# A graph network on one core: scaled tables, one scan direction and a bias product in its four graph convolutions

## The diff under test

The degree factor is split: `dinv[src]` is multiplied into a table when the table is written, so a gathered row needs no factor (layer 3) or only the edge weight (layer 2), and the own row needs none. `dinv[dst]` is positive and is drawn out of the relu: the bias enters as a second product of one row (bias times the root of the degree, K = 1) into the same accumulation, and the factor is applied afterwards, in one step with the residual (`scalar_tensor_tensor`) or with the mask. All four passes scan backwards; the second scan of pass n = 1, which carried the first half of its features from one end of a run to the other, is gone, and pass n = 0 stores that half apart (`t.u1`). Residual rows are stored and read as whole partition runs (2 KB each), the rows of the node lane as four consecutive nodes per partition. The normalisation loses two small steps, the node lane is run with a shorter lag, and the order of the steps on TensorE, ScalarE and VectorE is new. The attention pass writes its result twice, plain and scaled.

```diff
+def node_rows(table, first_row, g):
+
+    return table[bass.ds(first_row + g * GROUP, GROUP), :].rearrange("(p j) f -> p j f", p=P)
...
-        attention_pass(nc, c, e, r, bank, t.x1, t.x2)
-        gcn_pass(nc, c, e, r, bank, 0, t.x2, e.src_at_start, False, t.y1, None, t.x3)
-        gcn_pass(nc, c, e, r, bank, 1, t.y1, e.src_at_end, True, t.x3, t.x2, None)
-        gcn_pass(nc, c, e, r, bank, 2, t.x3, e.src_at_start, False, t.z1, None, out)
-        gcn_pass(nc, c, e, r, bank, 3, t.z1, e.src_at_end, True, out, t.x3, None)
+        attention_pass(nc, c, e, r, bank, t.x1, t.x2, t.x2s)
+        gcn_pass(nc, c, e, r, t, bank, 0, t.x2s, t.y1s, None)
+        gcn_pass(nc, c, e, r, t, bank, 1, t.y1s, None, None)
+        gcn_pass(nc, c, e, r, t, bank, 2, t.x3s, t.z1s, out)
+        gcn_pass(nc, c, e, r, t, bank, 3, t.z1s, None, out)
...
             def _(sp):
...
+                        sp.dma_start(degree[s][:, :], root_degree[bass.ds(at(g) * GROUP, GROUP)].rearrange("(o n) -> o n", o=1))\
+                          .then_inc(S["degree_in"][s], 16)
...
-                        sp.dma_start(tiles(res_rows[s][:, :]), group_rows(residual_table, 0, at(g))).then_inc(S["res_in"][s], 16)
+                        if n == 1:
+                            sp.dma_start(tiles(both[s][:, :])[:, :, 0:HID2], partition_runs(t.u1, at(g))
+                                         .rearrange("p (j f) -> p j f", j=TILES)).then_inc(S["plain_in"][s], 16)
+                        sp.dma_start(res_rows[s][:, :], partition_runs(residual_table, at(g))).then_inc(S["res_in"][s], 16)
...
+                        if weighted:
+                            wait_alone(sp, S["passed"], S["plain_rows"], g + 1)
+                            sp.dma_start(partition_runs(t.u1, at(g)), plain[s][:, :]).then_inc(S["plain_out"][s], 16)
...
+                    if g is not None and n == 1:
+                        s = u
+                        wait_alone(sp, S["passed"], S["normed"], g + 1)
+                        sp.dma_start(partition_runs(t.x3, at(g)), rows[s][:, :]).then_inc(S["res_out"][s], 16)
+                        wait_alone(sp, S["passed"], S["scaled_rows"], g + 1)
+                        sp.dma_start(group_rows(t.x3s, 0, at(g)), tiles(scaled_rows[s][:, :])).then_inc(S["stored"][s], 16)
...
             def _(pool):
...
+                    g = live(i, 6)
+                    if g is not None and n == 0:
+                        s = (u - 6) % 4
+                        wait_alone(pool, S["passed"], S["plain_rows"], g + 1)
...
+                        pool.tensor_tensor(by_tile(rows[s], HID2), by_tile(plain[s], HID2),
+                                           over_features(columns(e.y1_scale, g), HID2), ALU.mult).then_inc(S["rows"], 1)
...
             def _(pe):
                 def step(i, u):
                     g = live(i, 0)
+                    if g is not None and lane:
...
+                        transpose_tiles(pe, nb_x, n_rows[u], c).then_inc(S["n_turned"], 1)
+                    g = live(i, 2)
+                    if g is not None:
...
+                            last = pe.transpose(b_rows[:, j * out_wide:(j + 1) * out_wide],
+                                                y[s][0:out_wide, j * P:(j + 1) * P], c.ident[0:out_wide, 0:out_wide])
+                        last.then_inc(S["y_turned"], 1)
...
+                            transpose_tiles(pe, nb_sum, n_sum[s], c).then_inc(S["n_sum_turned"], 1)
+                    g = live(i, 0)
                     if g is not None:
...
                         if lane:
                             wait_alone(pe, S["passed"], S["n_xT"], g + 1)
...
+                            pe.matmul(nb_hid[0:out_wide, :], c.gcn_w[n][:, :], n_xT[s][:, :], start=True, stop=True)\
+                              .then_inc(S["n_hid"], 1)
...
+                    g = live(i, 1)
+                    if g is not None:
...
+                        pe.matmul(b_product[0:out_wide, :], c.gcn_w[n][:, :], agg[s][0:wide, :], start=True, stop=False)
+                        pe.matmul(b_product[0:out_wide, :], bias_row, degree[m][0:1, :], start=False, stop=True)\
+                          .then_inc(S["product"], 1)
+                    g = live(i, 0)
                     if g is not None and lane:
...
+                        wait_alone(pe, S["passed"], S["n_y1T"], g + 1)
...
+                        pe.matmul(nb_hid2[lane_at2:lane_at2 + out_wide, :], c.gcn_w[n + 1][:, :], n_y[s][0:out_wide, :],
+                                  start=True, stop=True).then_inc(S["n_hid2"], 1)
...
             def _(act):
...
+                        if n == 0:
...
+                            act.copy(plain[s4][:, :], b_rows[:, 0:TILES * HID2]).then_inc(S["plain_rows"], 1)
+                        if n == 1:
...
+                            act.copy(tiles(both[s4][:, :])[:, :, HID2:D], by_tile(b_rows, HID2)).then_inc(S["plain_rows"], 1)
...
+                        if n == 1:
+                            act.wait_ge(S["normed"], g + 1)
...
+                            for j in range(TILES):
+                                of = slice(j * D, (j + 1) * D)
+                                last = act.activation(scaled_rows[s][:, of], rows[s][:, of], ACT.Identity,
+                                                      scale=columns(e.dinv3, g, j))
+                            last.then_inc(S["scaled_rows"], 1)
...
             def _(dve):
                 def step(i, u):
                     g = live(i, 0)
...
+                        from_ = src_rows[u]
+                        if weighted:
...
+                            dve.tensor_tensor(by_tile(src_scaled[s], wide), by_tile(src_rows[u], wide),
+                                              over_features(columns(e.w2, g), wide), ALU.mult).then_inc(S["src_scaled"], 1)
...
+                        dve.tensor_tensor(summed[s][:, :], from_[:, :], own_rows[u][:, :], ALU.add).then_inc(S["summed"], 1)
...
+                            for j in range(TILES):
+                                of = slice(j * D, (j + 1) * D)
+                                last = dve.scalar_tensor_tensor(res[s][:, of], from_[:, of], columns(sum_scale, g, j),
+                                                                res_rows[s][:, of], ALU.mult, ALU.add)
+                            last.then_inc(S["residual"], 1)
...
-                        dve.tensor_tensor(by_tile(own_scaled[s], wide), by_tile(own_rows[u], wide),
-                                          over_features(self_norm[:, cols], wide), ALU.mult).then_inc(S["own_scaled"], 1)
...
-                        dve.tensor_tensor(by_tile(src_scaled[s], wide), by_tile(src_rows[u], wide),
-                                          over_features(norm[:, cols], wide), ALU.mult).then_inc(S["src_scaled"], 1)
...
-                        dve.tensor_tensor_scan(y[s][0:wide, flow], mask[s][0:wide, flow], b_own[0:wide, flow],
-                                               0.0 if begin else y[(s - 1) % 4][0:wide, entry],
-                                               ALU.mult, ALU.add).then_inc(S["own_done"], 1)
...
-                        dve.tensor_tensor(by_tile(rows[s], row_wide), by_tile(b_rows, row_wide),
-                                          over_features(place_mask[:, bass.ds(at(g) * TILES, TILES)], row_wide),
-                                          ALU.mult).then_inc(S["rows"], 1)
...
 def attention_pass
...
+                        for j in range(TILES):
+                            of = slice(j * D, (j + 1) * D)
+                            last = act.activation(x2s_rows[s][:, of], x2_rows[s][:, of], ACT.Identity,
+                                                  scale=e.dinv2[:, bass.ds(at(g) * TILES + j, 1)])
+                        last.then_inc(S["x2s_rows"], 1)
```

More of the change, by code:

```diff
@@ L157, in build @@
         c.gcn_b = [sb(f"gcn_b{n}", [P, 1]) for n in range(4)]
+        c.l2_row, c.l3_row1, c.l3_row2 = (sb(n, [P, D]) for n in ("l2_row", "l3_row1", "l3_row2"))
+        c.eps = sb("eps", [P, 1])
         e = Named()
@@ L908, in edge_scalars @@
         line = [sb(f"line{n}", [QUARTER, 4, P]) for n in range(2)]
-        own = [sb(f"own{n}", [P, COLS]) for n in range(2)]
-        weight, weighted_src = sb("weight", [P, COLS]), sb("weighted_src", [P, COLS])
+        weight, above, below, squared2, squared3 = (sb(n, [P, COLS]) for n in
+                                                    ("weight", "above", "below", "squared2", "squared3"))
         with nc.Block() as block:
@@ L942, in _ @@
                 dve.wait_ge(S["turned"], 1)
-                for n in range(2):
-                    last = dve.tensor_copy(own[n][:, :], bank[n][:, 0:COLS])
+                for n, own in enumerate((e.dinv2, e.dinv3)):
+                    last = dve.tensor_copy(own[:, :], bank[n][:, 0:COLS])
                 link(last)
[L946 to L950, removed]
+                dve.tensor_scalar(above[:, :], e.dinv2[:, :], 0.0, None, ALU.is_gt)
```

(125 more changed lines are left out.)

355 lines of the change are left out of this document (150 added, 205 removed).

## What the kernel has to compute

```python
# layer 2 (weighted edges); layer 3 is the same with weights of 1 and 128 features throughout
src, dst = edges + one self loop per node;  w = edge weights + ones
deg  = segment_sum(w, dst);  dinv = where(deg > 0, rsqrt(deg), 0)
norm = dinv[src] * w * dinv[dst]
conv(h, W, b) = segment_sum((h @ W)[src] * norm, dst) + b
x1 = relu(conv(x, W1, b1))          # layer 2: 128 -> 64 features
x2 = relu(conv(x1, W2, b2))         # layer 2: 64 -> 64
x  = layernorm(x + concat(x1, x2))  # layer 3: x = layernorm(x + x2)
```

## The kernel as it stood

| | before |
|---|---|
| time, median of 3 runs | 9407.92 us (9398.77 to 9410.56) |
| the profiled execution, time / span | 9401.96 us / 9400.2 us |
| TensorE busy | 7196.1 us (77%) |
| VectorE busy | 6318.6 us (67%) |
| ScalarE busy | 4521.3 us (48%) |
| GpSimd busy | 5835.3 us (62%) |
| mean granted TensorE clock | 0.807 of full speed |
| HBM read / written | 737.93 MB / 464.93 MB |

### Profiler output for the unedited kernel

The page is one execution under the profiler, slowest core; times in us unless marked ns, Lnnn a source line. Parts: engine busy times, 40 slices in busy tenths (PEclk is TensorE's granted clock), DMA queues, the critical chain, the costliest instruction groups (busy, mean ns, idle before and its releaser), DMA issues. The chain is left out here.

```text
span 9400.2 us, 136648 instructions
## 1 busy us (share of the span) xinstructions
PE 7196.1 (77%) x25919; PEld 4159.1 (44%) x25919; DVE 6318.6 (67%) x17950; ACT 4521.3 (48%) x9416; POOL 5835.3 (62%) x6504
## 2 busy tenths in 40 slices
PE   4556557999989999999899999978877667753332
PEld 3445553444444444444566666643333334431111
DVE  5777772222244445666799999988888889975554
ACT  3666663444434444555444444447763347742222
POOL 5777777777744444444455555557766556657777
PEclk7666668999999999999776776769985779975555
DMA  3333434555545554555222222228865569963332
GB/s 82 96 96 101 102 97 123 145 147 147 145 142 151 152 153 139 152 153 153 72 59 61 59 61 59 62 71 216 212 174 136 135 168 253 253 174 102 101 102 81
DMA packets 1710442, 1195.09 MB, mean 127 GB/s; under 512 B 311023, under 2 KB 1535212, under 8 KB 1710316
## 3 DMA queue, kind: packets, MB, share of 16 engines
q1 hardware_dynamic: 1554780, 956.15, 35.7%
q0 software_dynamic: 150528, 236.27, 10.7%
q10 hardware_dynamic: 5008, 1.32, 0.1%
HBM read 737.93 MB, written 464.93 MB: 128 GB/s over the span
## 5 line engine op out<-in xcount | busy, mean ns | idle before, releaser
L1427 PE MATMUL bank<-ident,gcn_summed 128*128 128x128 f32 (+1 forms) x1568 | 329.6, 349 | 1102.9 <-DVE gcn_summed L1577 1102.8
L1051 POOL DMA_INDIRECT conv_src_rows<-t_h,conv_at_src x784 | 808.3, 1031 | 305.9 <-issue 190.0
L1394 POOL DMA_INDIRECT gcn_src_rows<-t_x,gcn_at_src x784 | 810.7, 1034 | 238.9 <-issue 191.5
L1527 ACT ACTIVATE gcn_y<-bank,gcn_b 64x512 f32<-64x512 f32 (+1 forms) x392 | 268.4, 685 | 1300.4 <-PE bank L1465 1300.4
L1427 PEld LDWEIGHTS bank<-ident,gcn_summed 128*128 128x128 f32 (+1 forms) x1568 | 204.9, 163 | 1424.4 <-issue 1172.7
L1188 ACT ACTIVATE conv_phi<-bank,phi_b 128x512 f32<-128x512 f32 x588 | 404.0, 687 | 654.7 <-PE bank L1126 654.7
L692 PE MATMUL bank<-wskip,node_x1T 128*128 128x128 f32 x784 | 303.8, 491 | 506.1 <-ACT node_x1T L722 506.1
L1244 DVE SCALAR_TENSOR_TENSOR conv_hT<-bank,proj_b,conv_convT 128x512 f32<-128x512 f32 x98 | 73.6, 751 | 846.3 <-ACT conv_convT L1202 846.3
L1125 PE MATMUL bank<-conv_srcT,w_src 128*128 128x512 f32 x1176 | 606.8, 598 | 5.2 <-ACT conv_srcT L1163 3.9
L1126 PE MATMUL bank<-conv_ownT,w_own 128*128 128x512 f32 x1176 | 603.9, 595 | 0.0
L1110 PE MATMUL bank<-conv_mean,psi_w 128*128 128x512 f32 x1176 | 555.1, 594 | 2.6 <-ACT conv_convT L1202 2.6
(11 more groups left out here) (317 smaller groups left out, 20379.5 us busy)
## 6 DMA issues: line engine op xcount, KB each, us to landing
conv_inv<-inv_count SPq DMA_DIRECT2D x294, 256.0 KB
t_h<-node_h_rows SPq DMA_DIRECT2D x196, 256.0 KB
t_x<-node_x_rows SPq DMA_DIRECT2D x196, 256.0 KB, 3.7
t_h<-conv_rows SPq DMA_DIRECT2D x196, 256.0 KB
gcn_own_rows<-t_x SPq DMA_DIRECT2D x196, 256.0 KB
gcn_n_rows<-t_x SPq DMA_DIRECT2D x196, 256.0 KB
gcn_res_rows<-t_x SPq DMA_DIRECT2D x196, 256.0 KB, 3.6
node_x_rows<-x SPq DMA_DIRECT2D x98, 256.0 KB
```

The costliest lines, as they stand in the source:

```text
L1051: pool.indirect_dma_start(rows_[:, j * D:(j + 1) * D], None, table[:, :], bass.IndirectOffsetOnAxis(ap=index[:, j:j + 1], axis=0))\
L1394: pool.indirect_dma_start(src_rows[s][:, j * wide:(j + 1) * wide], None, table[:, :], bass.IndirectOffsetOnAxis(ap=at_src[u8][:, j:j + 1], ...
L1427: last = pe.transpose(b_agg[0:wide, j * P:(j + 1) * P], summed[s][:, j * wide:(j + 1) * wide], c.ident[:, :])
```

## Forecast, written ahead of the run

It took VectorE to bind the second pass, DMA and VectorE the third, GpSimd nearly the first and fully the fourth. Savings of 88, 70, 30 and 0 us, plus 5 lost, gave 9408 - 188 + 5 = 9225 us, range 9080 to 9370.

## Measured

Slower: a run takes 0.62% more time than it did.

| | before | after |
|---|---|---|
| time, median | 9408.67 us (9398.77 to 9410.56) | 9468.28 us (9463.54 to 9470.87) |
| ratio to before, 95% interval | | 1.0062 (1.005 to 1.0075) |
| profiled execution, time / span | 9401.96 / 9400.2 us | 9470.87 / 9469.0 us |
| TensorE busy | 7196.1 us (77%) | 7675.2 us (81%) |
| VectorE busy | 6318.6 us (67%) | 5863.0 us (62%) |

A forecast was written before the change was run, and what follows sets the result against it.

The forecast's parts named there:

- The step that failed: First pass: TensorE gains a bias product, no time given; the pass was put at 6.5 us per group.
- the limit of the second pass: Second pass: VectorE binds, 439.56 us busy of 500, 5.88 us per group.
- the 4.5 expected: Second pass: VectorE work per group after losing the second scan (1.27) and own-row scaling (0.39); 5.3 us with idle time.
- Second pass, 88 us to be saved: Second pass: pace falls from 6.68 to 5.8 us per group over 98 groups, 88 us saved.
- Third pass, 70 us to be saved by VectorE and longer packets: Third pass: VectorE loses two scalings near 0.68 us, half the big transfers' packets grow four times longer; 6.0 us per group.
- First pass, 30 us to be saved, as GpSimd was near its limit: First pass: VectorE sheds work, but GpSimd takes the masking product atop some 6.2 of 6.8 us; 6.5 us per group.
- The sum of the rest: Whole kernel: 9408 - 188 + 5 = 9225 us.
- Fourth pass: nothing: Fourth pass: GpSimd binds, 637.95 us busy of 800, the rest mostly issue, its instructions stay; no gain.
- 5 us were allowed: Attention: four more ScalarE scalings per group, with slack there, cost nothing to 10 us; 5 entered the sum.
- The strongest way to be slower: Passes one and three: TensorE-ScalarE node-lane chain at 7.9 us loses 110 us each, second gains 88; 9540 us; slower 0.13.

## Afterwards

### Why the prediction was wrong

The forecast was 9225 us, from 9408, with 9080 to 9370 as the range; the kernel took 9468.28. The main cause of the measured loss is the bias as a one-row product: two fp32 records over 512 columns, 1.07 to 1.12 us per group on TensorE at the upper clock level and 1.96 at the lower, in TensorE's list of steps in all four passes. With that product alone left out, the changed kernel took 9206.74 us, 0.9797 of the kernel before on the same chip (9397.5); with it in bf16, and so about a third as long, 9270.44 us. Added alone to the kernel before, such a product made it 90 us slower (9487.8).

The profile before had its price: the weight product, which has 128 rows in the first and third pass, is two records per group. In the third pass (7750 to 8250 us):

```profile
...
L1465 PE MATMUL bank<-gcn_agg,gcn_w 128*128 128x512 f32 x148 | 75.6, 592 | 0.0
...
```

- *The step that failed: the bias product was named for the first pass and given no time, and in the second and third pass it was not in the sum at all.* With one row it is no shorter than with 128: where it was added to the kernel before, it took 640 ns a record in the third pass, and products of 128 rows in the same stretch 592 to 645. Its cost in the changed kernel, as the time that leaving it out gave back, is 83, 93 and 84 us in the three passes, 263 us with the fourth.
- *VectorE was taken as the limit of the second pass and, with the DMA engines, of the third, so that part of what it lost would be gained.* Its work per group fell, in the second pass from 5.88 to 272.53/56 = 4.87 us, not quite to the 4.5 expected, and in the third from 6.09 to 4.59; the pace still rose, from 6.68 to 7.14 and from 6.72 to 6.97 us. In the first and third pass the path from TensorE to ScalarE and back now sets it. TensorE's own work, 6.26 and 6.22 us per group, would have fitted into the old paces of 6.80 and 6.72; with its wait for ScalarE's copy, 0.58 and 0.76 us (33.8 and 43.4 us in 400), it makes 6.84 and 6.98, within 0.01 us of the measured paces. A forecast that frees one engine has to add up every other engine of that stretch with its new work and its waits.
- *Second pass, 88 us to be saved.* It lost 36. The bias product doubled TensorE's multiplication there (1.97 and 1.96 us at a granted clock of 0.50), and in the new order TensorE waits 0.95 us per group for the relu behind it, with 0.96 without the product. Without the product the pass took 621.5 us against 678.8 before, 57 saved, at the same clock of 0.50. Added to the kernel before, the product cost this pass 3 us; that the new order of steps is why it costs 93 here is argued from the waits and was not tested.
- *Third pass, 70 us to be saved by VectorE and longer packets.* It lost 20; without the product it saved 63.
- *First pass, 30 us to be saved, as GpSimd was near its limit.* It lost 12; without the product it saved 71. GpSimd did become the limit then, but at 6.08 us per group instead of 6.5: it waited for no other engine there, with gathers of 1.06 us where 1.13 had been counted, and its copy took 0.19 us where it had taken 0.49.
- *The sum of the rest came out by luck.* The gain of 183 us that was forecast is nearly what the change brings without the product (191 us), but its parts are not: 30, 88, 70 and 0 us were forecast for the four passes and 5 us lost ahead of them; 71, 57, 63 and 22 came, and 17 were lost.
- *Fourth pass: nothing.* GpSimd kept it, as forecast; its pace went from 10.70 to 10.53 us, 18 us in all. Ahead of the passes 5 us were allowed and 19 came, 15 of them before attention begins; where exactly was not tried.
- *The strongest way to be slower, a ring of waits of 7.9 us between TensorE and ScalarE, through the two products and relus of the nodes without edges.* The ring was there and set the pace of the first and third pass, at 6.87 us in the first; the mechanism was right and its price too high. Besides the two products that the forecast named, the main product and the one-row product stand in it. With part of the normalisation taken out of its ScalarE side the third pass lost 70 us and the whole kernel took 9392.74 us, the time of the kernel before (9397.5). So in the third pass that edit does nearly as much as leaving the product out (84 us); in the first it gave 9 us against 83, and in the second none against 93.

The Trainium skill, "TensorE: Matmul & The Clock Gate", in the section "Why this matters for your kernels", says that a single product with 32 rows takes as long as one with 128; the runs show the same for one row, with 640 ns against 592 to 645. The Trainium skill, "FP8 and Floating Point Precision", in "TensorE Precision Notes", says that true fp32 takes four passes through the array; here the fp32 product was 3.3 times, not four times, as long as the one in bf16 (1.05 against 0.32 us to the next start).

### What to carry to other kernels

Folding a bias into the accumulation saves a step elsewhere and cost a whole product on TensorE here: price it as a product of the same columns and number format with all its rows (640 ns a record against 592 to 645), and at the clock that this stretch is granted (1.07 us a group at 1.00, 1.96 at 0.50). Before a gain on the busiest engine is counted, put the new load of each other engine, and its waits in the ring that it stands in, beside the old pace; here TensorE was 18% idle in the first pass, its new load of 6.26 us still fitted into 6.80, and the wait for ScalarE took it past. If the row is wanted, bf16 for this one product gave back three quarters of its cost.

### What was not expected of the hardware

In the first pass of the changed kernel VectorE's scaling of the gathered rows, 0.684 us on average before, takes 0.67 us as a rule and up to 1.12 us (min, median and max in ns in this view of its line):

```profile
...
L1634 DVE TENSOR_TENSOR gcn_src_scaled<-gcn_src_rows,e_w x58: 665/667/1123, 6400.0 to 6793.2; 128x512 f32<-128x512 f32 x58
...
```

The long ones, 25 of more than 0.7 us, all run beside the masking product that GpSimd has taken over, as here in the timeline:

```profile
...
6606.35 0.62 POOL L1452 TENSOR_TENSOR gcn_rows<-gcn_plain,e_y_scale 128x256 f32<-128x256 f32 x1
6606.45 1.08 DVE L1634 TENSOR_TENSOR gcn_src_scaled<-gcn_src_rows,e_w 128x512 f32<-128x512 f32 x1
...
```

In the kernel without the one-row product none is longer than 0.669 us in such a stretch, and none of them runs beside a masking product there:

```profile
...
L1633 DVE TENSOR_TENSOR gcn_src_scaled<-gcn_src_rows,e_w x50: 665/667/669, 6399.5 to 6697.0; 128x512 f32<-128x512 f32 x50
...
```

Whether this cost any of the end time was not tried; VectorE was not the limit there. The Trainium skill, "SBUF — State Buffer", in "Who interferes with whom", says that a VectorE instruction with two inputs in SBUF contends with a GpSimd instruction that reads SBUF; the trace agrees (1.08 us beside 0.62 us of GpSimd).

TensorE's granted clock in the second pass was 0.61 before, a mean between its two levels, with TensorE 66% busy, and 0.50 after, its lower level (1.2 GHz), with 77% busy. In the first pass it was 1.00, its upper level (2.4 GHz), after (92% busy), and 0.91 with the normalisation applied earlier (busy throughout). That 0.91 is a mean as well. In rows of 2 us the clock of that run is 1.00 and falls to 0.50 for a moment about every 20 us, though TensorE is busy without a gap; each of the two falls shown here comes while it runs a group's transpositions:

```profile
core 0: us, PE busy (x), PEclk, DMA share, GB/s
...
6510.00:6512.00 2.00, 2.00 (x5) 1.00 0.73 195
...
6514.00:6516.00 2.00, 2.00 (x9) 0.50 0.83 241
...
6530.00:6532.00 2.00, 2.00 (x6) 1.00 0.86 152
...
6534.00:6536.00 2.00, 2.00 (x9) 0.50 1.06 343
...
```

TensorE's own work had been 6.26 us per group at a clock of 1.00 in the changed kernel; here the pass ran at 400/59.7 = 6.70 us (358/6 groups), so the falls cost some 0.4 us per group, by estimate. No run was made on what brought this about.
